# Router-bias wait, four units in flight, and an earlier start of gate-up in a two-layer transformer kernel

### Which function is being tuned?

```python
x = L0_attn_x                                   # (8, 512, 256), one batch element per core
x = x + _L0_attn_ref(_layernorm(x), ...)        # 16 query heads of 16, 4 key groups, RMS norm, RoPE, causal, float16
x = x + _L0_ffn_ref(_layernorm(x), ...)         # shared SwiGLU and 8 experts of 176, top 2, weights by sigmoid router
x = x + _L1_attn_ref(_layernorm(x), ...)        # 16 heads of 128, RoPE, causal, float32
x = x + _L1_ffn_ref(_layernorm(x), ...)         # 8 GELU experts of 128, top 2

# _L0_attn_ref
q = _rmsnorm(x @ wq + bq, q_norm_scale); k = _rmsnorm(x @ wk + bk, k_norm_scale); v = x @ wv + bv
logits = einsum('btgrh,bsgh->bgrts', rope(q) * head_scale, rope(k)) * head_scale
out = einsum('bgrts,bsgh->btgrh', softmax(where(causal, logits, min)), v) @ wo + bo

# _L0_ffn_ref
shared_out = _swiglu(x, Wg_s, Wu_s, Wd_s)
probs = sigmoid(x @ Wr + br + rb)               # br and rb are the two router biases
w = top-2 of probs, divided by their sum
return shared_out + sum over e of _swiglu(x, Wg[e], Wu[e], Wd[e]) * w[..., e:e + 1]
```

### What does the change do?

In the prologue, the sum of the two router biases (`rbias`) is moved from VectorE's prologue to slot `SHARED_AT[0] - 1`, the projection weights are loaded after the small tables, ScalarE makes the RMS variance (`rs_var`) that VectorE made, keys are padded ahead of queries, and the copy of the shared expert's weights is moved behind the exponentials of unit 0. In the first half a unit's two score tiles share one bank, so four units can be in flight, TensorE draws scores three units ahead, and every fourth copy of transposed probabilities goes to ScalarE. The first half's way from z to gate-up is laid out in four slots instead of seven: `SHARED_AT[0]` goes from 24 to 21, and with it `PAIRS_UNTIL` from 22 to 19. The 16 routed gate-up steps of the first half are spread over the 11 slots from 23 instead of the 8 from 26. The split of the down weights stays at slot 27, and the second half keeps its slots.

```diff
 VALUES_AT = [H0 * (u + 1) + 1 for u in range(HALVES)]
-SHARED_AT = [n + 7 for n in VALUES_AT]
+SHARED_AT = [VALUES_AT[0] + 4, VALUES_AT[1] + 7]
...
 ACT_COPIES = H0
+SCORES_AHEAD = 3
...
-GU_ON_ACT, GU_BEFORE_NORM = 4, 6
-GU_HIGH_AT = [1, 3, 5, 7]
-KEYS_LATE_AT = [8, 9, 10, 11]
-QUERIES_LATE_AT = 12
-DOWN_SPLIT_AT = SHARED_AT[0] + 3
+GU_ON_ACT, GU_BEFORE_NORM = 4, 5
+GU_HIGH_AT = [2, 4, 6, 8]
+KEYS_LATE_AT = [9, 10, 11, 12]
+QUERIES_LATE_AT = 13
+DOWN_SPLIT_AT = SHARED_AT[0] + 6
 HEADS_SPLIT_AT = [DOWN_SPLIT_AT + N_GROUPS, DOWN_SPLIT_AT + N_GROUPS + 1, SHARED_AT[1] + 2, SHARED_AT[1] + 3]
...
     rs_std = sb("a_rs_std", [P, NT * (H0 + G0)], F32)
+    rs_var = sb("a_rs_var", [P, NT * (H0 + G0)], F32)
     exp_first = sb("a_exp_first", [P, 1], F32)
...
     kT = sb("a_kT", [P, G0, S], F16)
-    a_nmax = sb("a_nmax", [P, 2, 2], F32)
+    a_nmax = sb("a_nmax", [P, 4, 2], F32)
     a_rsum = sb("a_rsum", [P, 2, H0], F32)
...
+        if n < H0:
+            return bank[n % 4][:, P_AT[k]:P_AT[k + 1]]
         return bank[2 * (n % 2 if n <= PAIRS_UNTIL else 0) + k][:]
+    def a_scores_free(n, k):
+        if n < H0:
+            return a_tile(n - 4, 1)
+        return a_tile(n - 2 if n <= PAIRS_UNTIL else n - 1, k)
+    def a_copier(n):
+        return n >= ACT_COPIES or n % 4 == 3
...
             sp.dma_start(xres[:, t, :], x[t * P:(t + 1) * P, :]).then_inc(x_loaded[t], 16)
-        sp.dma_start(w_in[:], a_wqkv).then_inc(a_w_loaded, 16)
         sp.dma_start(a_b_in[:], a_bqkv).then_inc(a_b_loaded, 16)
...
         sp.dma_start(scales[:], to_all(a_scales)).then_inc(a_rope_loaded, 16)
+        sp.dma_start(w_in[:], a_wqkv).then_inc(a_w_loaded, 16)
         sp.dma_start(rbias[:, 0, :], to_all(b_br)).then_inc(rbias_loaded, 16)
...
             padded_keys(pool, t).then_inc(qk_ready, 1)
+        for t in range(2, NT):
             padded_queries(pool, t).then_inc(qk_ready, 1)
...
         act.activation(rs_std[:], ms[:], ACT.Sqrt, scale=1.0 / HD0, bias=eps[:, 1:2]).then_inc(rs_std_ready, 1)
+        act.activation(rs_var[:], ms[:], ACT.Identity, scale=1.0 / HD0, bias=eps[:, 1:2]).then_inc(rs_std_ready, 1)
...
         act.activation(wo16[:], wo_in[:], ACT.Copy).then_inc(wo16_ready, 1)
-        b_high_shared(act)
         act.wait_ge(pads_cleared, 1)
...
             if a_real(n):
-                act.wait_ge(a_max_ready, a_tile(n, k))
+                act.wait_ge(a_max_ready, a_tile(n, 1 if n < H0 else k))
                 if k == 0 and n >= 2:
...
                                a_ps_s(n, k)[:, 0:TRI[2 * u + k]], ACT.Exp,
-                               bias=a_nmax[:, n % 2, k:k + 1]).then_inc(a_probs_ready, 1)
-        if ACT_COPIES <= n - 1 < SHARED_AT[0]:
+                               bias=a_nmax[:, n % 4, k:k + 1]).then_inc(a_probs_ready, 1)
+        if 0 <= n - 1 < SHARED_AT[0] and a_copier(n - 1):
             a_copy_pT(act, n - 1)
...
         dve.sem_inc(rope_tables_made, 1)
-        dve.wait_ge(rbias_loaded, 32)
-        chain.step(dve.tensor_tensor(rbias[:, 0, :], rbias[:, 0, :], rbias[:, 1, :], ALU.add))
         heads = H0 + G0
...
         chain.step(dve.reciprocal(rs[:], rs_std[:]))
-        chain.step(dve.tensor_scalar(ms[:], ms[:], 1.0 / HD0, RMS_EPS, ALU.mult, ALU.add))
         chain.done()
-        rsqrt_newton(dve, chain, rs[:], ms[:], rs_sq[:])
+        dve.wait_ge(rs_std_ready, 2)
+        rsqrt_newton(dve, chain, rs[:], rs_var[:], rs_sq[:])
         dve.wait_ge(pads_cleared, 1)
...
             padded_keys(dve, t).then_inc(qk_ready, 1)
+        for t in range(2):
             padded_queries(dve, t).then_inc(qk_ready, 1)
...
                 between()
-                if n - 2 < ACT_COPIES:
+                if n >= H0 and not a_copier(n - 2):
                     a_copy_pT(dve, n - 2)
             if a_real(n):
-                dve.wait_ge(a_scores_ps, a_tile(n, k))
-                dve.tensor_reduce(a_nmax[:, n % 2, k:k + 1], a_ps_s(n, k)[:, 0:TRI[2 * u + k]], AX.X, ALU.max,
+                dve.wait_ge(a_scores_ps, a_tile(n, 1 if n < H0 else k))
+                dve.tensor_reduce(a_nmax[:, n % 4, k:k + 1], a_ps_s(n, k)[:, 0:TRI[2 * u + k]], AX.X, ALU.max,
                                   negate=True).then_inc(a_max_ready, 1)
+        if 0 <= n - 2 and n < H0 and not a_copier(n - 2):
+            a_copy_pT(dve, n - 2)
...
             src = a_ps_pT[n % 2][:, 0:UNIT_BLOCKS[u] * P]
-            if n >= ACT_COPIES:
+            if n >= 1 and (a_copier(n) or a_copier(n - 1)):
                 eng.wait_ge(a_pT_ready, n)
+            if a_copier(n):
                 eng.activation(dst, src, ACT.Copy).then_inc(a_pT_ready, 1)
...
     def a_turn_keys(pe, p):
-        pe.wait_ge(qk_ready, 4 * p + 3)
+        pe.wait_ge(qk_ready, 4 * p + 2)
         for t in range(2 * p, 2 * p + 2):
...
-                if n >= 2:
-                    pe.wait_ge(a_probs_ready, a_tile(n - 2 if n <= PAIRS_UNTIL else n - 1, k))
+                if a_scores_free(n, k) > 0:
+                    pe.wait_ge(a_probs_ready, a_scores_free(n, k))
                 pe.matmul(a_ps_s(n, k)[:, 0:TRI[i]], qT[:, r, i * P:(i + 1) * P], kT[:, g, 0:TRI[i]],
...
         for n in range(N_SLOTS):
+            if n == VALUES_AT[0] + 1:
+                a_scalar_zT(act, 0)
             a_scalar_unit(act, n)
+            if n == 0:
+                b_high_shared(act)
             if n in GU_HIGH_AT:
...
             for u in range(HALVES):
-                if n == VALUES_AT[u] + 1:
+                if u == 1 and n == VALUES_AT[u] + 1:
                     a_scalar_zT(act, u)
...
+            if n == VALUES_AT[0] + 2:
+                a_vector_y(dve, 0)
+                dve.wait_ge(a_y_ready, 1)
+                norm[0][0]()
+            if n == VALUES_AT[0] + 3:
+                norm[0][2]()
+            if n == VALUES_AT[1] + 3:
+                a_vector_y(dve, 1)
+                dve.wait_ge(a_y_ready, 2)
+            if n == VALUES_AT[1] + 4:
+                norm[1][2]()
+            if n == VALUES_AT[1] + 5:
+                norm[1][4]()
             for u in range(HALVES):
-                if n == VALUES_AT[u] + 3:
-                    a_vector_y(dve, u)
-                    dve.wait_ge(a_y_ready, u + 1)
-                if n == VALUES_AT[u] + 4:
-                    norm[u][2]()
-                if n == VALUES_AT[u] + 5:
-                    norm[u][4]()
                 if n == SHARED_AT[u]:
                     b_low_xT(dve, u)
+                if n == SHARED_AT[u] - 1 and u == 0:
+                    dve.wait_ge(rbias_loaded, 32)
+                    chain.step(dve.tensor_tensor(rbias[:, 0, :], rbias[:, 0, :], rbias[:, 1, :], ALU.add))
+                    chain.done()
                 if n == SHARED_AT[u] + 1:
...
                     a_vector_z(dve, chain, u)
-                if n == VALUES_AT[u] + 3:
-                    norm[u][0]()
-                    norm[u][1]()
-                if n == VALUES_AT[u] + 4:
-                    norm[u][3]()
                 if n == SHARED_AT[u] + 1:
                     router[u][1]()
+            if n == VALUES_AT[0] + 2:
+                norm[0][1]()
+            if n == VALUES_AT[0] + 3:
+                norm[0][3]()
+                norm[0][4]()
+            if n == VALUES_AT[1] + 3:
+                norm[1][0]()
+                norm[1][1]()
+            if n == VALUES_AT[1] + 4:
+                norm[1][3]()
             if n == QUERIES_LATE_AT + 1:
...
         pe.wait_ge(masks_made, 1)
-        a_scores(pe, 0)
+        for n in range(SCORES_AHEAD):
+            a_scores(pe, n)
         for n in range(N_SLOTS):
-            if n < PAIRS_UNTIL:
+            if n == VALUES_AT[0] + 1:
+                a_turn_z(pe, 0)
+            if n + SCORES_AHEAD < H0:
+                a_scores(pe, n + SCORES_AHEAD)
+            if H0 <= n + 1 <= PAIRS_UNTIL:
                 a_scores(pe, n + 1)
...
             for u in range(HALVES):
-                if n == SHARED_AT[u] - 1:
+                if u == 1 and n == SHARED_AT[u] - 1:
                     b_turn_x(pe, u)
...
             a_values(pe, n - 2)
+            if n == VALUES_AT[0] + 1:
+                a_outputs(pe, 0)
+            if n == SHARED_AT[0] - 1:
+                b_turn_x(pe, 0)
             if n == KEYS_LATE_AT[0] - 1:
...
                 b_gate_up(pe, t, e)
-            for u in range(HALVES):
-                if n == VALUES_AT[u] + 1:
-                    a_turn_z(pe, u)
-                if n == VALUES_AT[u] + 2:
-                    a_outputs(pe, u)
+            if n == VALUES_AT[1] + 1:
+                a_turn_z(pe, 1)
+            if n == VALUES_AT[1] + 2:
+                a_outputs(pe, 1)
             b_tensor_downs(pe, n)
```

### What does the profiler show before the change?

The page is one execution under the profiler, slowest core; times in us unless marked ns, Lnnn a source line. Parts: engine busy times, 40 slices in busy tenths (PEclk is TensorE's granted clock), DMA queues, the critical chain, the costliest instruction groups (busy, mean ns, idle before and its releaser), DMA issues.

```text
span 384.4 us, 7064 instructions; the slowest of 8 cores (376.2 to 384.4 us)
## 1 busy us (share of the span) xinstructions
PE 343.7 (89%) x2362; PEld 281.1 (73%) x2362; DVE 311.6 (81%) x787; ACT 222.1 (58%) x486; POOL 155.8 (41%) x141
## 2 busy tenths in 40 slices
PE   6487768799898998779999999999999999988996
PEld 2145436588788998657788888888888888774895
DVE  5478974776748657896999999999999999937876
ACT  3379877697334324355665567666656656742841
POOL 5059404065105102341655454555445427340534
PEclk9889997999999999986999999999999999999989
DMA  4899500000000000262543121444322122000001
GB/s 106 304 302 305 141 2 0 3 0 3 2 0 2 1 2 2 52 176 101 167 107 112 28 56 29 111 109 109 82 60 55 29 55 56 1 2 1 2 0 57
DMA packets 11880, 26.24 MB, mean 68 GB/s; under 512 B 2490, under 2 KB 3652, under 8 KB 11716
## 3 DMA queue, kind: packets, MB, share of 16 engines
q1 hardware_dynamic: 11844, 25.78, 23.6%
HBM read 17.39 MB, written 0.52 MB: 47 GB/s over the span
## 4 chain that ended last, share of the span: by engine, by line
PE 65%; DVE 18%; ACT 7%; issue 5%; DMA 3%; SPq 1%; DVEq 0%; ACTq 0%
PE bank L1646 9%; PE bank L1714 9%; PE bank L1744 8%; PE bank L1685 6%; PE bank L1764 6%; PE bank L1235 5%; PE bank L1731 5%; PE bank L2083 3%; PE bank L2062 3%; DMA rbias<-in_b 3%; PE bank L1263 3%; DVE a_nmax L765 2%; DVE c_probs L1580 2%; ACT a_probs L671 2%; PE bank L805 2%
## 5 line engine op out<-in xcount | busy, mean ns | idle before, releaser
L1436 POOL TENSOR_TENSOR c_turn<-c_raw,cosT 128x512 f32<-128x512 f32 (+2 forms) x34 | 42.5, 1252 | 93.6 <-ACT c_raw L1467 91.6
L1394 POOL TENSOR_TENSOR c_w_lo<-c_w_raw,c_high 128x512 fp32r<-128x512 f32 x32 | 47.4, 1488 | 23.4 <-ACT c_high L1388 23.4
L1580 DVE TENSOR_SCALAR c_probs<-c_probs,c_rsum 128x128 f32<-128x128 f32 (+1 forms) x64 | 50.1, 806 | 0.0
L1467 ACT ACTIVATE c_raw<-bank,c_bias 128x512 f32<-128x512 f32 (+2 forms) x34 | 22.6, 665 | 44.0 <-PE bank L1646 44.0
L1714 PE MATMUL bank<-c_qkT 128*128 128x128 f32 (+3 forms) x128 | 44.8, 459 | 1.9 <-DVE c_qkT L1555 1.5
L1744 PE MATMUL bank<-c_pT,c_v 128*128 128x512 f32 (+2 forms) x192 | 44.8, 344 | 0.2 <-DVE c_zT L1591 0.2
L1646 PE MATMUL bank<-c_xT,c_high 128*128 128x512 f32 (+2 forms) x144 | 42.3, 379 | 0.5 <-issue 0.5
L1484 ACT ACTIVATE c_probs<-bank,c_nmax 128x128 f32<-128x128 f32 (+1 forms) x64 | 33.6, 529 | 10.7 <-DVE c_nmax L1568 9.4
L671 ACT ACTIVATE a_probs<-bank,a_nmax 128x128 f16<-128x128 f32 (+1 forms) x64 | 31.5, 530 | 11.6 <-DVE a_nmax L765 11.1
L1235 PE MATMUL bank<-b_gu_hi,b_xT 128*128 128x352 f32 x128 | 35.1, 332 | 2.1 <-DVE b_hid L1093 1.8
L1492 ACT ACTIVATE c_pT<-bank 128x512 fp32r<-128x512 f32 (+1 forms) x64 | 27.8, 434 | 11.0 <-PE bank L1731 11.0
(11 more groups left out here) (264 smaller groups left out, 903.7 us busy)
## 6 DMA issues: line engine op xcount, KB each, us to landing
c_cross<-c_raw SPq DMA_DIRECT2D x60, 128.0 KB, 2.3
c_w_raw<-in_c SPq DMA_DIRECT2D x1, 4096.0 KB, 33.4
c_w_raw<-in_c SPq DMA_DIRECT2D x4, 1024.0 KB, 5.1
b_gu_raw<-in_b SPq DMA_DIRECT2D x2, 1408.0 KB, 16.9
b_dn_raw<-in_b SPq DMA_DIRECT2D x1, 1664.0 KB, 20.8
d_up_raw<-in_d SPq DMA_DIRECT2D x4, 256.0 KB, 3.0
d_dn_raw<-in_d SPq DMA_DIRECT2D x4, 256.0 KB, 3.2
xres<-x SPq DMA_DIRECT2D x4, 128.0 KB, 2.8
```

The source lines that it names most:

```text
L1394: pool.tensor_tensor(head_low(h)[:, cols], head_raw(h)[:, cols], head_high(h)[:, cols].bitcast(F32), ALU.subtract).then_inc(w_lo, 1)
L1436: pool.tensor_tensor(turn[:, j, cols], raw[:, h % 2, j, cols], cosT[:, cols], ALU.mult).then_inc((first_cos if first else qk_cos)[j], 1)
L1580: dve.tensor_scalar(pr, pr, c_rsum[:, h % 2, i:i + 1], None, ALU.mult).then_inc(c_probs_ready[i], 1)
```

### How fast was the old version?

| What | Value |
|---|---|
| time, median of 3 runs | 382.79 us (382.42 to 385.87) |
| the profiled execution | 386.09 us, span of its slowest core 384.4 us |
| busy share: PE, DVE, ACT, POOL | 89%, 81%, 58%, 41% |
| first scores on TensorE (start of unit 0) | 25.22 us |
| transposed queries of the second half copied (L754) | 39.00 us |
| reciprocal of the first half's row sums (L787) | 44.36 us |
| first half's gate-up starts (L1235) | 63.02 us |
| second half's z turned on TensorE (L915) | 96.64 us |

### What was expected?

Small waits were taken to bound the prologue, nearly full ScalarE and VectorE the first half, with TensorE idle time usable around gate-up. Terms -5.0 + 1.5 - 2.5 = -6.0 us gave 376.8 us, range 372 to 381 us.

### Did it help?

The edit cost 2.3% of the run time.

The changed kernel is slower: it took 391.56 and 392.66 us, against a median of 382.87 us (381.29 to 385.87, 6 runs) for the kernel before, a ratio of 1.0229 with a 95% interval of 1.017 to 1.0289. In some executions of either kernel the cores of a die run at a lower granted clock and the time is some per cent longer; such executions, four of the changed kernel's six (408.47 to 421.56 us) among them, are left out of all times and ratios here.

What follows compares the result with a forecast made beforehand.

Steps and rivals of the forecast that it cites:

- Starting gate-up three slots earlier brings 2.5 us: Around the first half's gate-up: sixteen steps over eleven slots instead of eight use TensorE's idle time, net -2.5 us, least certain.
- The bias wait and the fillers give 5.0 us: Prologue: VectorE's router-bias wait and TensorE's filler matmuls shortened, less later projection weights, -5.0 us, all on the path.
- The wait of 4.89 us: Prologue: VectorE idles 4.89 us for two router-bias loads only the router needs; its removal was counted at 4.5 us.
- the 0.8 us for them: Prologue: keys padded ahead of queries let TensorE's filler matmuls start earlier and spread out, about 0.8 us gained.
- The price of loading the projection weights later: Prologue: projection weights issued three places later cost 0.3 us.
- ScalarE's additions cost a net 1.5 us in the first half: First half's units: ScalarE gets the shared weights' copy and four probability copies, four units in flight offset some; net +1.5 us.
- Its four copies were put at 2.0 us: First half's units: four of sixteen copies of transposed probabilities on ScalarE, estimated at 0.5 us each, 2.0 us in all.
- the 1.3 us that four units in flight were to win back: First half's units: four units in flight fill the last gaps of ScalarE and VectorE, about 1.3 us over 16 units.
- The later stages only start earlier: Later stages: untouched by the change, they should only start earlier; no separate size given.
- The way to the other side: Five slots around first gate-up stretch 1.5 us each, ScalarE pays 2.8 us, outweighing the prologue: 388 us; slower given 0.06.

### Why was the prediction wrong?

The forecast was 376.8 us, 6.0 us faster; the kernel took 391.56 and 392.66 us, 2.3% slower than 382.87 us (95% interval 1.7 to 2.9%). The main cause is the third part of the change, the way from the first half's attention output to its gate-up products in four slots instead of seven, with gate-up started three slots earlier: from the first half's softmax row sums to the second half's the median core took 55.3 us instead of 51.0 us, and with that part alone taken back 52.3 us, the whole kernel 386.74 us. The second cause is the first half's units, 21.7 us instead of 19.1 us from first scores to row sums; with the four copies of transposed probabilities back on VectorE that stretch took 19.6 us. The third is the prologue, about 1.0 us. With the third part, the copies and the later load of the projection weights all taken back an execution took 382.91 us, the time of before.

**Starting gate-up three slots earlier brings 2.5 us: this is the step that failed most, it cost 4.3 us.** The price of a slot was taken as the sum of TensorE's work in it, and the step assumed that gate-up work done earlier brings the later stages forward. But a slot with a routed gate-up step has a second bound: a ring of second exponential, tanh, the two products that make the step's hidden values, the next maximum, the next exponential and the copy of the probabilities through the queues of ScalarE and VectorE. It takes 3.48 us, which is also what TensorE needs for two steps and a unit's attention. So slots with two steps hid it, and a slot with one step pays 3.48 us for half the steps: TensorE, busy 13.71 of 14 us in two-step slots before, was busy 17.16 of 21 us in three slots with two steps and three with one. That the ring and not the single pair of score banks holds a one-step slot was shown by letting the maximum go ahead of the hidden products: the interval behind a one-step slot fell from 3.48 to 2.43 us with nothing else changed, while the intervals behind full two-step slots rose to up to 4.15 us, so that only 1.3 us came back. Packing two steps into every slot left nearly all intervals at 3.48 us, with TensorE busy throughout, and the kernel at 392.24 us. It had its last first-half step begun 7.0 us before the second row sums on one core, and they came no earlier for it: the path goes through the attention units, of which three more now run in slots with steps.

The ring is not the whole of it. By intervals on core 5 the 4.5 us there split into 1.6 us from the row sums to unit 20, 3.8 us from unit 20 to 31, less 0.9 us after it. In the 3.8 us, the cheap slots of 3.32, 2.88 and 2.22 us are replaced by three more of 3.48 us, which is 2.0 us, and the two intervals up to the first gate-up take 4.88 and 4.35 us where they took 3.63 and 3.81 us, 1.8 us. So 3.4 us lie ahead of the first routed step. Of the 1.6 us, 1.2 us are there by unit 19, and units up to 19 still had two pairs of score banks; the trace shows a maximum of unit 19 behind the residual and the norm's statistics, 3.0 us after its scores, so the squeezed norm does it there. At the interval of 4.88 us TensorE stands 2.35 us before the transposes of the normed rows, with the next unit's scores behind them, and the interval ran at a granted clock of 0.50 where that of 3.63 us before had 0.74. The 4.35 us had a granted clock of 0.93; on a core at 1.00 the same interval took 3.84 us, so about 0.5 us goes with the clock. How much of the rest is the norm and how much the single pair of banks was read from the trace only; no run separates them.

**The bias wait and the fillers give 5.0 us: failed, the prologue lost 1.0 us.** The wait of 4.89 us was read on the slowest core. On the other cores of the same execution it was 0 to 1.8 us, and 3.59 us on one, because a landing time differs from core to core. The two cores in the middle copied the tile behind that wait at 11.7 us; TensorE had projected it by 10.9 and 11.5 us, so taking the wait out could bring 0.8 and 0.2 us there. The filler matmuls ended late only on the slowest core too: from this copy to the first scores the median core took 8.6 us before and 8.5 us after, so the 0.8 us for them was 0.1 us. The price of loading the projection weights later was set at 0.3 us; the cast of the weights then started at 8.4 to 10.7 us instead of 7.0 to 8.7 us and became the new wait. With the weights loaded first again the median core's first scores came at 20.4 us instead of 21.2 us.

The Trainium skill ("DMA: Bandwidth & Descriptors", section "Rules for kernel authors") says that a transfer under 64 KB costs mostly overhead, and advises to issue a load early and wait for it late. Both kernels bear on it: the two bias loads of 4.0 KB each took 5.4 and 10.6 us to land on the profiled core before, more than the 4.5 us of the 388 KB of weights; and with the big load behind three small ones the weights became what the prologue waits for.

**ScalarE's additions cost a net 1.5 us in the first half: right in mechanism, 2.6 us in size.** Its four copies were put at 2.0 us; they take 0.48 to 0.49 us each, and moving them back brought 1.7 us against cores at full clock. Two terms were wrong. One is the 1.3 us that four units in flight were to win back: with the copies on VectorE the stretch still takes 19.6 us against 19.1 us, so against the 0.8 us of the shared weights' copy only some 0.3 us was won back. An engine that is over 90% busy leaves a deeper queue little to fill. The other was not in the sum: with ScalarE fuller, TensorE waited more, and its granted clock in this stretch, 1.00 on all eight cores before, fell below that on six of eight. The two that kept it took 21.3 us, the others up to 22.6 us.

**The later stages only start earlier: also not so.** From the second row sums to the last residual the median core took 54.4 us instead of 53.6 us. Two cores at a granted clock of 1.00 took 53.6 us as before; those at 0.97 took 54.4 to 54.5 us.

**The way to the other side** that was named, one pair of score banks and a squeezed norm stretching five slots around the first gate-up by 1.5 us each, was right in direction, and the squeezed norm is there in the trace: the measured time is slower even than its 388 us. But it was taken for the exception, and the slots' ring, which costs later, was not in it.

### What carries over to other kernels?

In a software pipeline the time of a slot is the larger of two things, the fullest engine's work and the longest ring through the engines' queues from one slot to the next; before spreading work over more slots, time a slot that holds less of it, because a ring that a full slot hides is paid in every slot that is touched. Work that fills an engine's idle time earlier brings something only if the path goes through that work. Work should be moved to the engine with room in that stage, not in the whole span: ScalarE is 58% busy over the span and over 90% in the stage that got the copies; filling the fuller engine also lets TensorE wait, which here went with a lower granted clock. And a wait for a load is read on all cores before it is priced, since one core's may be an outlier of several microseconds.

### What did the runs show of the hardware?

Two loads of a few kilobytes each, issued at the same place of the program, held VectorE for 0 us on two cores and for 0.40, 1.01, 1.01, 1.78, 3.59 and 4.89 us on the others, all in one execution; a landing time early in a kernel is a spread and not a number. The slot of gate-up steps and a unit's attention, in contrast, took 3.47 to 3.49 us from the second routed slot on in nearly all its repetitions on all eight cores, in the kernel before, the changed one and every experiment but the one with the maximum first, so that its stretches can be compared from single executions where the whole time moves by 1%. The exceptions (3.58 to 4.52 us) are single intervals.

TensorE's granted clock went with what the stage asked of the engine. With four of sixteen copies on ScalarE, the granted clock from first scores to first row sums was below 1.00 (2.4 GHz) on 37 of the 40 cores of five profiled executions; with the copies on VectorE on one of the 24 cores of three. On the cores that stayed at 1.00 the stretch took 21.3 us in the former, and 21.8 to 22.8 us at 0.85 or less. From 26 to 36 us TensorE was busy 6.0 to 6.1 us on the two cores of the changed kernel that kept the clock, 7.5 to 8.2 us before, and 6.6 to 7.1 us with the copies alone moved back. In the stretch from first row sums to gate-up, where TensorE waits most, core 5 was granted 0.82 before and 0.78 after the change; the changed kernel's core at 0.66 took 14.5 us for it, the seven at 0.74 to 0.84 took 13.1 us.
